# Rope part and mask of the attention scores: two f32r matmuls over joined operands in place of four

## The chip, the cores and the metric

The kernel runs on all 8 cores of one Trainium2 chip. Each core takes one of the 8 batch rows, with no exchange between cores. The metric is the device time of the slowest core, in microseconds.

## The reference

For each batch row: 224 queries of width 1024, normalised, attend to 750 context rows; a second normalised layer with sign weights follows. The part that counts here:

```python
kv_c = kv @ W_kvc                      # 750 x 256
q_nope, q_rope = heads(q_c @ W_uq), rope(heads(q_c @ W_qr))   # 16 heads x 128, 16 heads x 64
k_nope, k_rope = heads(kv_c @ W_uk), rope(kv_c @ W_kr)        # k_rope is shared by the heads
scores = (q_nope . k_nope + q_rope . k_rope) * scale
good = (k_ids <= seg) & (k_ids >= seg - 8)        # 9 keys at most for a query
scores = where(good, scores, -1e30)
out = softmax(scores) @ v @ W_o
```

## The kernel before

Every query sees at most 9 neighbouring keys. So the kernel writes a table of 751 key rows (rope part twice, 2 x 64, then the 256 compressed columns) to memory and gathers from it, by index, the 63 rows that 7 queries need, padded to 64. Two such groups make a tile of 128 gathered rows; there are 16 tiles (NT), and a block is two tiles (BT). The scores of a tile are 128 gathered keys by 224 columns (2 groups x 16 heads x 7 queries). The keys' up-projection is absorbed into the queries, so a key has three blocks of 128 rows: one of rope, two of compressed columns.

Products that need more than one f32r pass are split in a high and a low half: three matmuls, high by high, high by low and low by high.

The stages on TensorE, in order: the table (to 37 us), the compressed queries (to 48), the absorb stage over 8 pairs of heads (to 92), the scores and softmax over 8 blocks (to 135), then values, output projection and the second layer. Each engine takes its instructions in the order of the program; semaphores order the engines among each other.

Absorb stage, for a pair p: TensorE projects rope and nope parts (`query`, L1088), absorbs the pair before (`absorb`, through `three`, L967 to L969) and swaps the rope halves of this pair by a permutation matmul (`swap`, L1098). ScalarE makes the high halves: of the rope part before rotation (L512), of the rotated rope part (`rotated_high`, L503), of a later weight unit (L434), of the nope part (L523) and of the absorbed queries (L530). VectorE makes the low halves (L817, `rotated_low` L795, L827, L835) and rotates: L820 and L808 multiply by cosine and sine, L810 in `rotate` adds. One slot or two of the mask are written in each pair (`window_slot`, L732). The two heads of a pair lie in rows 0 to 63 and 64 to 127 of the rope operand `QR`; for each head the rows of the other head are zero (cleared by GpSimd at the start, L358), so that the keys' rope part, which the table holds twice, meets one head alone. For the last two pairs GpSimd makes three of the four low halves (L406), before it starts the last four gathers (L381).

Score stage, for a tile: `keys_t` transposes the gathered rows (L1070), ScalarE makes the keys' high half (`keys_high`, L497), VectorE the low half (`keys_low`, L787), and `score` sums ten matmuls into one result: a bf16 mask matmul over seven one-hot rows (L1143), six over the compressed blocks (L1150) and three over the rope block (`three`). For a block: ScalarE copies the scores (L551), TensorE turns them (L1164), VectorE takes the maximum (L854) and subtracts it (L856), ScalarE takes exp (L541), VectorE sums (L864) and normalises (L866, L868), TensorE turns back (L1172), ScalarE copies (L562), and two blocks later TensorE multiplies with the gathered rows (`weighted`, L1181), whose halves ScalarE and VectorE make (L567, L872).

Weights come in units through 8 slots by SyncE's queue; a unit is loaded when TensorE has used the unit 8 before it.

Of the kernel before, what the change touches and what calls it, by code (L numbers as in the profile page):

```python
# [19 lines left out]
B, N, D = 8, 224, 1024  # L20
LK = 750
H, HD = 16, 128
# [8 lines left out]
QG = 7  # L31
# [21 lines left out]

# [60 lines left out]
P_OH = P_BM + KG  # L114
PW = P_OH + GPT * ROWS_S


def constants():
# [19 lines left out]
    p[:QG, P_BM:P_BM + KG] = np.where(np.arange(QG)[:, None] == np.arange(KG)[None, :] // WIN, 0.0, NEG)  # L138
    p[np.arange(GPT * ROWS_S) % QG, P_OH + np.arange(GPT * ROWS_S)] = 1.0
    return c, p  # L140


def program(nc, x, ctx, seg, segg, kvc, kr, dq, uq, uk, qr, uv, wo, ff, ffn, bias, cst, pre, out):
# [5 lines left out]
    with es:  # L149
# [8 lines left out]
        def sem(name):  # L158
# [25 lines left out]
        QR = R2R[:, :].rearrange("p (s g h q) -> p s g h q", s=2, g=NGRP, h=H)  # L184
# [14 lines left out]
        PEN = [GF[0:QG, o + PW + NGRP * WIN * i:o + PW + NGRP * WIN * (i + 1)].rearrange("p (g j) -> p g j", j=WIN) for i in range(3)]  # L199
# [51 lines left out]
        ctx_dma = [sem(f"ctx_dma{i}") for i in range(NC)]  # L251
        kr_dma, table_dma, ident_dma = sem("kr_dma"), sem("table_dma"), sem("ident_dma")
# [5 lines left out]
            "clear qr_clear qr_lo_pool pt_clear idx_seg idx_mm idx_chain idx_ready mask_ready perm_ready "  # L258
# [3 lines left out]
            "qc_f nope_hi nope_lo rp_hi rp_lo swap_mm rope_t1 rope_t2 rope_sum qr_hi qr_lo abs_mm ql_hi ql_lo "  # L262
# [30 lines left out]
        def _(sp):  # L293
# [22 lines left out]
            sp.dma_start(SEG_I[0:QG, 1, :], segg).then_inc(pre_dma, 16)  # L316
# [24 lines left out]
        def _(pool):  # L341
# [278 lines left out]
        def _(dve):  # L620
# [44 lines left out]
            def norm_rstd(l):  # L665
# [12 lines left out]
                dve.wait_ge(S["ln_rstd"], l + 1)  # L678


            seg_t, seg_g = SEG_F[0:TQ, 0, 0:NT], SEG_F[0:QG, 1, :]

            def segments():

# [668 lines left out]
```

## Time and profile before

| | us |
|---|---|
| median of 3 runs (the runs: 214.74, 240.64, 244.48) | 240.64 |
| the profiled execution | 214.38 |
| its span on the slowest core (209.6 to 212.4 over the cores) | 212.4 |
| TensorE busy, share of the span | 197.0, 93% |
| VectorE busy | 133.4, 63% |
| ScalarE busy | 108.6, 51% |
| GpSimd busy | 67.3, 32% |

The span runs from the first instruction to the last; the time has some 2 us more around it. Busy shares are means over stages with different limits. Rows of the timeline merge instructions of one line that follow each other (x2, x3): the second number is the stretch from the first's start to the last's end. Line numbers are those of the kernel before.

### The profile page before, as it was taken

To read this page: it belongs to the slowest core of one execution; us is meant where nothing else is said; L and a number is where in the kernel's file an instruction comes from. 1 tells how busy PE (TensorE), PEld (TensorE's weight loads), DVE (VectorE), ACT (ScalarE), POOL (GpSimd) and SP (SyncE) were. 2 spreads that over 40 slices of the span, in tenths; PEclk is the share of its full clock that TensorE was granted. 3 is DMA by queue.
4 is the path that set the end of the run, shared out by engine and by line. 5 is a ranking of instruction groups with operands and counts; after the bars stand their busy time and mean duration, and the time that the engine had idled before them with its cause. 6 is when DMAs were issued, how large, how long until landed. Compare 5 with 4: busy or idle time off the path is not lost.

```text
span 212.4 us, 3655 instructions; the slowest of 8 cores (209.6 to 212.4 us)
## 1 busy us (share of the span) xinstructions
PE 197.0 (93%) x1289; PEld 183.8 (87%) x1289; DVE 133.4 (63%) x295; ACT 108.6 (51%) x232; POOL 67.3 (32%) x75
## 2 busy tenths in 40 slices
PE   1879999999999999979999998999999999799993
PEld 1548888899999999868999988999999998698992
DVE  0000588463699596758778877379345759787495
ACT  0211214442666556744777776367689542725350
POOL 8802423504656476269992000000000000002122
PEclk9999999999999999999999999999999999999998
DMA  5999942355888888775033304465999999300004
GB/s 145 286 304 331 338 158 77 78 146 163 255 229 242 262 231 280 203 193 202 3 100 99 103 1 131 168 170 185 297 288 308 324 352 318 137 0 0 3 24 151
DMA packets 19578, 38.67 MB, mean 182 GB/s; under 512 B 2425, under 2 KB 8296, under 8 KB 19560
## 3 DMA queue, kind: packets, MB, share of 16 engines
q1 hardware_dynamic: 16746, 33.23, 50.6%
q0 software_dynamic: 1024, 3.15, 5.0%
q10 hardware_dynamic: 1790, 2.06, 3.4%
q8 instruction: 10, 0.16, 0.3%
q14 instruction: 8, 0.07, 0.1%
HBM read 36.36 MB, written 2.07 MB: 181 GB/s over the span
## 4 chain that ended last, share of the span: by engine, by line
PE 71%; DMA 11%; DVE 6%; ACT 6%; issue 3%; POOL 1%; ACTq 1%; POOLq 0%
PE ps L1088 10%; PE ps L1232 10%; PE ps L1025 8%; PE ps L1181 6%; PE ps L1233 5%; DMA split_f<-in_ctx 5%; PE ps L1150 4%; PE ps L1054 4%; DMA w_raw<-in_wo 4%; PE ps L967 4%; PE ps L969 4%; PE ps L968 4%; PE ps L1273 2%; PE ps L1070 2%; DMA w_raw<-in_uk 2%
## 5 line engine op out<-in xcount | busy, mean ns | idle before, releaser
L1232 PE MATMUL ps<-heads_split,w_high 128*128 128x448 f32 x128 | 40.8, 377 | 1.6 <-DVE w_low L633 1.6
L434 ACT ACTIVATE w_high<-w_raw 128x512 fp32r<-128x512 f32 x40 | 25.0, 628 | 19.4 <-DMA w_raw<-in_wo 13.2
L1025 PE MATMUL ps<-split_f 128*125 128x256 f32 x96 | 28.8, 445 | 6.3 <-DMA split_f<-in_kvc 4.3
L1233 PE MATMUL ps<-heads_split,w_low 128*128 128x224 f32 x128 | 33.8, 264 | 0.0
L633 DVE TENSOR_TENSOR w_low<-w_raw,w_high 128x512 fp32r<-128x512 f32 x32 | 21.9, 690 | 14.2 <-ACT w_high L434 13.4
L1025 PEld LDWEIGHTS ps<-split_f 128*125 128x125 f32 x96 | 19.6, 218 | 11.3 <-DMA split_f<-in_kvc 4.2
L1088 PE MATMUL ps<-parts,w_raw 128*128 128x224 f32 x144 | 28.6, 353 | 0.0
L416 POOL TENSOR_TENSOR gathered_split<-gathered,gathered_split 128x448 fp32r<-128x448 f32 x2 | 2.5, 1230 | 81.9 <-ACT gathered_split L441 81.9
L1232 PEld LDWEIGHTS ps<-heads_split,w_high 128*128 128x128 f32 x128 | 24.0, 188 | 4.3 <-DVE w_low L633 2.4
L1088 PEld LDWEIGHTS ps<-parts,w_raw 128*128 128x128 f32 x144 | 26.6, 190 | 0.1
L353 POOL TENSOR_TENSOR w_low<-w_raw,w_high 128x512 fp32r<-128x512 f32 x16 | 20.8, 1300 | 18.6 <-ACT w_high L434 18.0
L1233 PEld LDWEIGHTS ps<-heads_split,w_low 128*128 128x128 f32 x128 | 24.4, 191 | 0.0
L754 DVE TENSOR_TENSOR parts<-ps,consts 125x64 f32<-125x64 f32 x12 | 2.1, 220 | 24.6 <-PE ps L1013 24.6
L381 POOL DMA_INDIRECT gathered<-key_table,idx x16 | 15.6, 976 | 3.6 <-issue 2.8
L1273 PE MATMUL ps<-gathered_split,split 128*128 128x224 f32 x128 | 15.1, 276 | 0.3 <-POOL gathered_split L416 0.2
L1273 PEld LDWEIGHTS ps<-gathered_split,split 128*128 128x128 f32 x128 | 14.6, 192 | 0.6 <-POOL gathered_split L416 0.4
L1150 PE MATMUL ps<-split,parts_split 128*128 128x224 f32 x96 | 14.8, 288 | 0.3 <-DVE split L835 0.3
L1181 PE MATMUL ps<-probs_t,gathered 128*128 128x224 f32 x64 | 13.8, 356 | 0.8 <-ACT probs_t L562 0.8
L1150 PEld LDWEIGHTS ps<-split,parts_split 128*128 128x128 f32 x96 | 12.1, 192 | 0.7 <-DVE split L835 0.5
L1181 PEld LDWEIGHTS ps<-probs_t,gathered 128*128 128x128 f32 x64 | 11.4, 190 | 0.9 <-ACT probs_t L562 0.9
L377 POOL TENSOR_TENSOR gathered<-parts 125x64 f32<-125x64 f32 x12 | 5.0, 433 | 22.4 <-DVE parts L754 22.4
L872 DVE TENSOR_TENSOR split<-ps,split 128x448 fp32r<-128x448 f32 x16 | 9.7, 620 | 2.5 <-ACT split L567 1.9
(154 smaller groups left out, 421.7 us busy)
## 6 DMA issues: line engine op xcount, KB each, us to landing
w_raw<-in_wo SPq DMA_DIRECT2D x32, 256.0 KB, 6.2
gathered<-in_ffn SPq DMA_DIRECT2D x8, 512.0 KB, 3.7
split_f<-in_ff SPq DMA_DIRECT2D x8, 512.0 KB, 7.1
w_raw<-in_uq SPq DMA_DIRECT2D x16, 192.0 KB, 3.9
split_f<-in_ctx SPq DMA_DIRECT2D x5, 500.0 KB, 12.9
w_raw<-in_uk SPq DMA_DIRECT2D x8, 256.0 KB, 3.6
w_raw<-in_uv SPq DMA_DIRECT2D x8, 256.0 KB, 3.7
w_raw<-in_dq SPq DMA_DIRECT2D x6, 256.0 KB, 13.4
```

What stands on the lines that cost most here:

```text
L353: pool.tensor_tensor(WLO[:, u % NW, 0:WIDTH[u]], WRAW[:, u % NW, 0:WIDTH[u]], WHI[:, u % NW, 0:WIDTH[u]].bitcast(f32), ALU.subtract).then_ ...
L381: pool.indirect_dma_start(out=G[:, t, :], out_offset=None, in_=table, in_offset=bass.IndirectOffsetOnAxis(ap=IDX[:, t:t + 1], axis=0)).the ...
L434: act.activation(WHI[:, u % NW, 0:WIDTH[u]], WRAW[:, u % NW, 0:WIDTH[u]], ACT.Copy).then_inc(S["w_hi_act"], 1)
L633: dve.tensor_tensor(WLO[:, u % NW, 0:WIDTH[u]], WRAW[:, u % NW, 0:WIDTH[u]], WHI[:, u % NW, 0:WIDTH[u]].bitcast(f32), ALU.subtract).then_i ...
L872: dve.tensor_tensor(CS[:, 1, :, t, :], ps2(pv_bank(t)), CS[:, 0, :, t, :].bitcast(f32), ALU.subtract).then_inc(S["cs_lo"], 1)
L1025: last = pe.matmul(PS[0:CK, 6 + e, 0:KVC], CTX[:, c, CK * k:CK * (k + 1)], KVW[:, k, :], start=(k == 0), stop=(k == KD - 1))
L1088: last = pe.matmul(dst, raw_tile(u, k), QCF[:, k, :], start=(k == 0), stop=(k == KC - 1))
L1150: pe.matmul(dst, KT[:, t % KTR, zk, w, :], queries, start=False, stop=False)
L1181: last = pe.matmul(psn(pv_bank(t), d), G[:, t, 2 * R + 128 * d:2 * R + 128 * (d + 1)], PT[:, t % PTR, :, :, :].rearrange("p h g q -> p (h ...
L1232: pe.matmul(out_, whi, x2, start=first, stop=False)
L1233: return pe.matmul(out_[:, 0:N], wlo, x2[:, 0:N], start=False, stop=final)
L1273: return pe.matmul(psn(ff_bank[m]), w, Y[:, k, z, :], start=(k == 0 and z == 0), stop=(k == KD - 1 and z == 1))
```

## The change

The rope operand of the queries is laid out anew. Both heads of a pair now go to rows 0 to 63. Operand A has the high halves in rows 0 to 63 and the low halves in rows 64 to 127; against the keys' high half, which the table holds twice, one matmul gives high by high and high by low. Operand B has the high halves in rows 0 to 63 again and seven one-hot rows in rows 64 to 70; the other side, `KL`, has the keys' low half in rows 0 to 63 and the mask, now f32r, in rows 64 to 70: one matmul over 71 rows gives low by high and the mask. A score has eight matmuls.

For this the rope's sum is written by two adds of 64 rows into `TURNED` (two buffers, so the sum of a pair waits for the copies of the pair but one before), ScalarE writes the high half twice, VectorE writes the low half of all pairs in one instruction each, and the keys' low half is made by two instructions. GpSimd no longer takes part, nor does it clear the operand; the one-hot rows come from memory through GpSimd's queue, and the constant block is 224 columns narrower. Everything that makes the mask moves from rows 0 to 6 to rows 64 to 70 (those lines are left out here).

```diff
-        QR = R2R[:, :].rearrange("p (s g h q) -> p s g h q", s=2, g=NGRP, h=H)
+        QR_A, QR_B = (R2R[:, H * N * i:H * N * (i + 1)].rearrange("p (g h q) -> p g h q", g=NGRP, h=H) for i in range(2))
+        LOWER, UPPER, MASKED, K_B = slice(0, R), slice(R, 2 * R), slice(R, R + QG), slice(0, R + QG)
...
-        MV = sb("mask", [128, NGRP * KG], bf16)
+        KL = sb("rope_low_mask", [128, NT, 128], f32r)
+        TURNED = sb("turned", [128, 2, 2, N])
-        OH = sb("query_onehot", [128, GPT * ROWS_S], bf16)
...
-            pool.memset(R2R[:, :].bitcast(f32), 0.0).then_inc(S["qr_clear"], 1)
-            pool.memset(MV[:, :], 0.0).then_inc(S["clear"], 1)
-            pool.memset(OH[:, :], 0.0).then_inc(S["clear"], 1)
+            pool.dma_start(R2R[MASKED, H * N:2 * H * N], hot.bitcast(f32r)).then_inc(hot_dma, 16)
...
-            for t in range(G_EARLY):
-                pool.wait_ge(g_dma[t], 16)
-            for i, q in enumerate(range(PAIRS - 2, PAIRS)):
-                pool.wait_ge(S["qr_hi"], q + 1)
-                for e in range(2 if q < PAIRS - 1 else 1):
-                    half = slice(R * e, R * (e + 1))
-                    turned = QR[half, :, :, 2 * q + e, :]
-                    pool.tensor_tensor(turned[:, 1, :, :], TMP[half, 1, :].rearrange(grouped, q=QG), turned[:, 0, :, :].bitcast(f32),
-                                       ALU.subtract).then_inc(S["qr_lo_pool"], 1)
-                    pool.wait_ge(S["qr_lo_pool"], 2 * i + e + 1)
-            pool.wait_ge(S["mask_ready"], 1)
             for t in range(G_EARLY, NT):
                 gather(t)
...
             def rotated_high(q):
                 act.wait_ge(S["rope_sum"], q + 1)
-                for e in range(2):
-                    half = slice(R * e, R * (e + 1))
-                    ins = act.activation(QR[half, 0, :, 2 * q + e, :], TMP[half, 1, :].rearrange(grouped, q=QG), ACT.Copy)
-                ins.then_inc(S["qr_hi"], 1)
+                source = TURNED[LOWER, q % 2, :, :].rearrange("p e (g q) -> p g e q", q=QG)
+                act.activation(QR_A[LOWER, :, 2 * q:2 * q + 2, :], source, ACT.Copy).then_inc(S["qr_hi"], 1)
+                act.activation(QR_B[LOWER, :, 2 * q:2 * q + 2, :], source, ACT.Copy).then_inc(S["qr_b"], 1)
...
-                slots = MV[0:QG, :].rearrange("p (g k) -> p g k", k=KG)
+                slots = KL[MASKED, :, :].rearrange("p t (g k) -> p (t g) k", k=KG)
...
-                    dve.memset(slots[:, :, QG * WIN:KG], NEG)
-                    dve.tensor_copy(OH[0:QG, :], PRE[0:QG, P_OH:P_OH + GPT * ROWS_S]).then_inc(S["mask_ready"], 1)
+                    dve.memset(slots[:, :, QG * WIN:KG].bitcast(f32), NEG).then_inc(S["mask_ready"], 1)
...
             def keys_low(t):
 
                 dve.wait_ge(S["kt_hi"], t + 1)
-                dve.tensor_tensor(KT[:, t % KTR, 1, :, :], turned_keys(t), KT[:, t % KTR, 0, :, :].bitcast(f32),
+                dve.tensor_tensor(KL[LOWER, t, :], turned_keys(t)[LOWER, 0, :], KT[LOWER, t % KTR, 0, 0, :].bitcast(f32), ALU.subtract)
+                dve.tensor_tensor(KT[:, t % KTR, 1, 1:1 + KV, :], turned_keys(t)[:, 1:1 + KV, :], KT[:, t % KTR, 0, 1:1 + KV, :].bitcast(f32),
                                   ALU.subtract).then_inc(S["kt_lo"], 1)
 
             def rotated_low(q):
                 dve.wait_ge(S["qr_hi"], q + 1)
-                for e in range(2) if q < PAIRS - 1 else (1,):
-                    half = slice(R * e, R * (e + 1))
-                    turned = QR[half, :, :, 2 * q + e, :]
-                    ins = dve.tensor_tensor(turned[:, 1, :, :], TMP[half, 1, :].rearrange(grouped, q=QG), turned[:, 0, :, :].bitcast(f32),
-                                            ALU.subtract)
-                ins.then_inc(S["qr_lo"], 1)
+                dve.tensor_tensor(QR_A[UPPER, :, 2 * q:2 * q + 2, :], TURNED[LOWER, q % 2, :, :].rearrange("p e (g q) -> p g e q", q=QG),
+                                  QR_A[LOWER, :, 2 * q:2 * q + 2, :].bitcast(f32), ALU.subtract).then_inc(S["qr_lo"], 1)
 
             def rotate(p):
 
-                if p == 0:
-                    dve.wait_ge(S["qr_clear"], 1)
-                elif p < PAIRS - 1:
-                    dve.wait_ge(S["qr_lo"], p)
-                else:
-                    dve.wait_ge(S["qr_lo_pool"], 2)
                 dve.wait_ge(S["swap_mm"], p + 1)
...
-                dve.tensor_tensor(TMP[:, 1, :], TMP[:, 0, :], TMP[:, 1, :], ALU.add).then_inc(S["rope_sum"], 1)
+                if p >= 2:
+                    dve.wait_ge(S["qr_b"], p - 1)
+                    dve.wait_ge(S["qr_lo"], p - 1)
+                for e in range(2):
+                    half = slice(R * e, R * (e + 1))
+                    ins = dve.tensor_tensor(TURNED[LOWER, p % 2, e, :], TMP[half, 0, :], TMP[half, 1, :], ALU.add)
+                ins.then_inc(S["rope_sum"], 1)
...
-                if 0 <= q < PAIRS - 2:
+                if 0 <= q < PAIRS - 1:
                     rotated_low(q)
...
-                pe.matmul(dst, MV[:, 128 * t:128 * (t + 1)], OH[:, :], start=True, stop=False)
...
-                        pe.matmul(dst, KT[:, t % KTR, zk, w, :], queries, start=False, stop=False)
+                        pe.matmul(dst, KT[:, t % KTR, zk, w, :], queries, start=(zk == zq == 0 and w == 1), stop=False)
                 if t == 0:
-                    pe.wait_ge(S["qr_lo"], PAIRS - 1)
-                    pe.wait_ge(S["qr_lo_pool"], 3)
-                rotated = [QR[:, z, GPT * t:GPT * (t + 1), :, :].rearrange("p g h q -> p (g h q)") for z in range(2)]
-                last = three(dst, KT[:, t % KTR, 0, 0, :], KT[:, t % KTR, 1, 0, :], *rotated, False, True)
+                    pe.wait_ge(S["qr_lo"], PAIRS)
+                    pe.wait_ge(S["qr_b"], PAIRS)
+                    pe.wait_ge(hot_dma, 16)
+                rotated, masked = (z[rows, GPT * t:GPT * (t + 1), :, :].rearrange("p g h q -> p (g h q)")
+                                   for z, rows in ((QR_A, slice(0, 2 * R)), (QR_B, K_B)))
+                pe.matmul(dst, KT[:, t % KTR, 0, 0, :], rotated, start=False, stop=False)
+                last = pe.matmul(dst, KL[K_B, t, :], masked, start=False, stop=True)
                 last.then_inc(S["s_mm"], 1)
```

## Rows read from the trace of the kernel before

**Rows 1.** The page's first line: the span.

```profile
span 212.4 us, 3655 instructions; the slowest of 8 cores (209.6 to 212.4 us)
```

**Rows 2.** Busy time by stretch: us; each engine's busy time (instructions); granted clock; DMA share; GB/s.

```profile
95.00:125.00 30.00, 29.11 (x234) 28.47 (x235) 23.91 (x54) 21.33 (x53) 17.16 (x18) 1.00 0.29 96
```

**Rows 3.** Timeline (start, length, engine, line) of TensorE: projections of pairs 4 and 5.

```profile
66.85 3.58 PE L1088 MATMUL ps<-parts,w_raw 128*128 128x224 f32 x18
...
71.83 3.57 PE L1088 MATMUL ps<-parts,w_raw 128*128 128x224 f32 x18
```

**Rows 4.** Timeline: one turn of the VectorE and ScalarE loop, absorb stage.

```profile
75.10 0.39 DVE L810 TENSOR_TENSOR tmp<-tmp 128x224 f32<-128x224 f32 x1
...
75.41 0.40 DVE L732 TENSOR_TENSOR mask<-window,block_mask 7x288 bf16<-7x288 bf16 x1
...
75.53 0.83 ACT L503 ACTIVATE heads_split<-tmp 64x224 fp32r<-64x224 f32 x2 [1.31 <-DVE tmp L810]
...
76.38 0.63 ACT L434 ACTIVATE w_high<-w_raw 128x512 fp32r<-128x512 f32 x1
...
76.91 0.53 ACT L523 ACTIVATE parts_split<-ps 128x448 fp32r<-128x448 f32 x1
...
77.47 0.62 DVE L827 TENSOR_TENSOR parts_split<-ps,parts_split 128x448 fp32r<-128x448 f32 x1 [0.29 <-ACT parts_split L523]
...
78.01 1.15 DVE L835 TENSOR_TENSOR split<-ps,split 128x448 fp32r<-128x448 f32 x2
...
79.49 0.39 DVE L810 TENSOR_TENSOR tmp<-tmp 128x224 f32<-128x224 f32 x1
```

**Rows 5.** Timeline: waits for weight loads, and the end of the absorb stage.

```profile
71.99 0.63 ACT L434 ACTIVATE w_high<-w_raw 128x512 fp32r<-128x512 f32 x1 [2.21 <-DMA w_raw<-in_uk]
...
81.00 0.63 ACT L434 ACTIVATE w_high<-w_raw 128x512 fp32r<-128x512 f32 x1 [0.27 <-DMA w_raw<-in_uk]
...
82.04 0.63 ACT L434 ACTIVATE w_high<-w_raw 128x512 fp32r<-128x512 f32 x1 [0.40 <-DMA w_raw<-in_uk]
...
87.77 0.34 PE L967 MATMUL ps<-parts_split,w_high 128*128 128x224 f32 x1 [0.23 <-DVE parts_split L827]
...
88.33 0.39 DVE L808 TENSOR_TENSOR tmp<-ps,consts 128x224 f32<-128x224 f32 x1 [0.17 <-POOL heads_split L406]
...
90.06 1.14 DVE L835 TENSOR_TENSOR split<-ps,split 128x448 fp32r<-128x448 f32 x2
...
91.30 0.84 POOL L406 TENSOR_TENSOR heads_split<-tmp,heads_split 64x224 fp32r<-64x224 f32 x1 [3.01 <-ACT heads_split L503]
...
92.28 0.34 PE L967 MATMUL ps<-heads_split,parts_split 128*128 128x224 f32 x1 [0.54 <-POOL heads_split L406]
```

**Rows 6.** Timeline: one block of the score stage, on three engines.

```profile
105.06 0.55 DVE L787 TENSOR_TENSOR parts_split<-ps,parts_split 128x384 fp32r<-128x384 f32 x1
...
105.92 0.26 PE L1143 MATMUL ps<-query_onehot,mask 128*128 128x224 bf16 x1
...
106.57 0.42 ACT L541 ACTIVATE parts<-parts 112x256 f32<-112x256 f32 x1
...
107.02 0.42 DVE L864 TENSOR_REDUCE stat<-parts 112x4 f32<-112x256 f32 x1 [0.63 <-ACT parts L541]
...
107.03 1.68 PE L1181 MATMUL ps<-probs_t,gathered 128*128 128x224 f32 x8
...
108.03 0.55 DVE L787 TENSOR_TENSOR parts_split<-ps,parts_split 128x384 fp32r<-128x384 f32 x1
...
108.70 1.25 DVE L872 TENSOR_TENSOR split<-ps,split 128x448 fp32r<-128x448 f32 x2
...
109.86 0.55 DVE L787 TENSOR_TENSOR parts_split<-ps,parts_split 128x384 fp32r<-128x384 f32 x1
```

**Rows 7.** Chain of work in order of time, and the page's DMA queues: the start.

```profile
2.14 9.93 DMA split_f<-in_ctx
...
q0 software_dynamic: 1024, 3.15, 5.0%
```

More of the change, by code:

```diff
@@ L113 @@
 P_BM = P_J9 + WIN
-P_OH = P_BM + KG
-PW = P_OH + GPT * ROWS_S
+PW = P_BM + KG
 def constants():
@@ L137, in constants, with program @@
     p[:, P_J9:P_J9 + WIN] = np.arange(WIN) - LOOKBACK
[L138 to L143, printed above, removed]
+    p[R:R + QG, P_BM:P_BM + KG] = np.where(np.arange(QG)[:, None] == np.arange(KG)[None, :] // WIN, 0.0, NEG)
+    hot = (np.arange(H * N) % QG == np.arange(QG)[:, None]).astype(np.float32)
+    return c, p, hot
+def program(nc, x, ctx, seg, segg, kvc, kr, dq, uq, uk, qr, uv, wo, ff, ffn, bias, cst, pre, hot, out):
     f32, f32r, i32, bf16 = mybir.dt.float32, mybir.dt.float32r, mybir.dt.int32, mybir.dt.bfloat16
@@ L198, in program @@
         PRE = GF[:, o:o + PW]
-        PEN = [GF[0:QG, o + PW + NGRP * WIN * i:o + PW + NGRP * WIN * (i + 1)].rearrange("p (g j) -> p g j", j=WIN) for i in range(3)]
+        PEN = [GF[MASKED, o + PW + NGRP * WIN * i:o + PW + NGRP * WIN * (i + 1)].rearrange("p (g j) -> p g j", j=WIN) for i in range(3)]
         assert NT * TW <= (KD - 2) * D and o + PW + 3 * NGRP * WIN <= GATH_N
@@ L251, in program @@
         ctx_dma = [sem(f"ctx_dma{i}") for i in range(NC)]
+        hot_dma = sem("hot_dma")
         kr_dma, table_dma, ident_dma = sem("kr_dma"), sem("table_dma"), sem("ident_dma")
@@ L678, in norm_rstd @@
                 dve.wait_ge(S["ln_rstd"], l + 1)
-            seg_t, seg_g = SEG_F[0:TQ, 0, 0:NT], SEG_F[0:QG, 1, :]
+            seg_t, seg_g = SEG_F[0:TQ, 0, 0:NT], SEG_F[MASKED, 1, :]
             def segments():
@@ L705, in window_mask @@
             def window_mask(part):
-                a_, b_ = IDX_T[0:QG, 3, :], IDX_T[0:QG, 4, :]
+                a_, b_ = IDX_T[MASKED, 3, :], IDX_T[MASKED, 4, :]
                 k_, g_, h_ = PEN
@@ L714, in window_mask @@
                     chain(dve.tensor_tensor(k_, seg_g[:, :, None].to_broadcast(rep),
-                                            PRE[0:QG, P_J9:P_J9 + WIN][:, None, :].to_broadcast(rep), ALU.add))
+                                            PRE[MASKED, P_J9:P_J9 + WIN][:, None, :].to_broadcast(rep), ALU.add))
                     chain(dve.tensor_scalar(g_, k_, 0.0, None, ALU.is_ge))
@@ L721, in window_mask @@
                     chain(dve.tensor_tensor(g_, g_, a_[:, :, None].to_broadcast(rep), ALU.subtract))
-                    chain(dve.tensor_scalar(WINDOW[0:QG, :, :], g_, -NEG, None, ALU.mult))
-                    chain(dve.tensor_copy(BLOCK[0:QG, :], PRE[0:QG, P_BM:P_BM + QG * WIN]))
+                    chain(dve.tensor_scalar(WINDOW[MASKED, :, :], g_, -NEG, None, ALU.mult))
+                    chain(dve.tensor_copy(BLOCK[MASKED, :], PRE[MASKED, P_BM:P_BM + QG * WIN]))
             def window_slot(q):
-                slots = MV[0:QG, :].rearrange("p (g k) -> p g k", k=KG)
+                slots = KL[MASKED, :, :].rearrange("p t (g k) -> p (t g) k", k=KG)
                 if q < QG:
                     rep = [QG, NGRP, WIN]
-                    block_mask = BLOCK[0:QG, WIN * q:WIN * (q + 1)]
-                    dve.wait_ge(S["clear"], 2)
-                    dve.tensor_tensor(slots[:, :, WIN * q:WIN * (q + 1)], WINDOW[0:QG, :, :], block_mask[:, None, :].to_broadcast(rep), ALU.add)
-                else:
-                    dve.memset(slots[:, :, QG * WIN:KG], NEG)
-                    dve.tensor_copy(OH[0:QG, :], PRE[0:QG, P_OH:P_OH + GPT * ROWS_S]).then_inc(S["mask_ready"], 1)
+                    block_mask = BLOCK[MASKED, WIN * q:WIN * (q + 1)]
+                    dve.tensor_tensor(slots[:, :, WIN * q:WIN * (q + 1)], WINDOW[MASKED, :, :], block_mask[:, None, :].to_broadcast(rep), ALU.add)
+                else:
+                    dve.memset(slots[:, :, QG * WIN:KG].bitcast(f32), NEG).then_inc(S["mask_ready"], 1)
             def x_sums():
@@ L1331 @@
     shared["bias"] = a["ffn_bias"].reshape(KD, 128).T
-    shared["cst"], shared["pre"] = constants()
+    shared["cst"], shared["pre"], shared["hot"] = constants()
     shared = {k: np.ascontiguousarray(v) for k, v in shared.items()}
```

8 lines of the change are left out of this document (4 added, 4 removed).

## The prediction

> **What bounds the kernel now.** I read the page first, then the busy time by stretches, then the timeline engine by engine in the two stages that the change touches. All of it is one execution: a span of 212.4 us [rows 1], 214.38 us as a time, so 1.98 us lie around the span. The median of the three runs, 240.64 us, is 12% above it and the lowest, 214.74 us, 0.2%; the trace explains only an execution like its own, and the forecast is for such a one.
>
> Between 95 and 125 us TensorE is busy 29.11 of 30 us at a granted clock of 1.00 [rows 2]. That suggests that each matmul taken out is won. The reader is to see in the timelines that this is not so: in both stages a second loop runs almost as long as TensorE's.
>
> The absorb stage (48 to 92 us) has one period for each pair of heads. TensorE's period is 71.83 - 66.85 = 4.98 us [rows 3]. Beside it runs a loop of VectorE and ScalarE: the rope sum (L810, 75.10), ScalarE's two copies of it (L503, 75.53), a weight copy (L434), the high half of the next pair's queries (L523, 76.91), VectorE's low half of it (L827, 77.47), two absorbed low halves (L835), and the next rope sum at 79.49 [rows 4]. That is 79.49 - 75.10 = 4.39 us, since both engines take their instructions in order. It has 0.59 us of slack, and is held back where ScalarE waits for a weight load: 2.21 us at 71.99, 0.27 at 81.00 and 0.40 at 82.04 [rows 5].
>
> The score stage (92 to 127 us) has a period of two tiles: 109.86 - 105.06 = 4.80 us [rows 6]. TensorE does not wait in it. But VectorE's loop (keys' low half, maximum, subtract, ScalarE's exp, sum, normalise, keys' low half, two sums' low halves) waits only 0.63 us for exp, and about 0.21 us ahead of L872 at 108.70: L787 ends at 108.03 + 0.55 = 108.58, 0.12 us before, and VectorE's neighbours overlap by about 0.09 us where nothing waits (two L835 take 1.15 us, one L827 of the same size 0.62 [rows 4]).
>
> **The change part by part.**
>
> *Two matmuls fewer for a tile.* The ten matmuls of a score take 107.03 - 105.92 = 1.11 us, 0.111 each [rows 6]. Two go: 0.22 us a tile, 0.44 us a period, 16 x 0.22 = 3.55 us in all. I take a matmul over 71 rows at the price of one over 128; no row shows one, the lower end is that price too (the columns are the same) and the upper one a second slot, 0.11 a tile.
>
> *What of this is gained.* The VectorE loop has to follow. Of its 0.63 us, exp takes 0.42 and two hand-overs about 0.10, so 0.11 can go, and the 0.21: 4.80 - 0.32 = 4.48 us. The low half of the keys becomes two instructions of 128 and 256 columns. L787 takes 0.55 us for 384 columns [rows 6] and L827 0.62 for 448 [rows 4], 1.09 ns a column: 0.27 + 0.41 = 0.68 us, 0.13 more than now. With the overlap of 0.09 it is 0.04, so the bounds are 0.04 and 0.13 a tile; I take 0.08, the middle. The loop is then 4.64 us, above TensorE's 4.36, and a period gains 0.16 us, not 0.44. Five such periods give 0.8 us. The first four tiles stand before that loop closes; their 4 x 0.22 = 0.89 us is shared with ScalarE's copies between them, and I take 0.55. The stage: -1.35 us, bounds -0.6 (the split costs all) and -3.4 (TensorE alone decides).
>
> A rule speaks against the split: the Trainium skill, "VectorE: DVE Perf Modes", section on the TRN2 errata, says that a VectorE instruction pays a fixed cost each time, and gives an fp32 two-tensor add as N + 151 cycles at 0.96 GHz. For one instruction the rows agree: L810, with 224 columns, has 0.39 us against 0.391 by the rule. As an estimate from that page the split costs 151 cycles, 0.157 us, a tile; the sum by it is the third rival's.
>
> *The rope's sum.* One add over 128 rows (0.39 us, L810) becomes two over 64, because both heads now go to rows 0 to 63. Time follows columns, not rows: 64 x 224 copies or adds are as long as 128 x 224 ones. The follower of L810 starts 0.31 us after it, so the second add costs 0.31 to 0.39 us; I take 0.35. No row shows an add that reads rows 64 to 127 and writes rows 0 to 63; the upper bound is in the second rival.
>
> *ScalarE's copies.* Two of 64 x 224 (0.83 us together, 0.415 each [rows 4]) become two of 64 x 448, since the high halves are wanted in both operands. With L434 at 0.63 us for 512 columns, a column costs 0.215 / 288 = 0.75 ns, so 0.58 us each: +0.33 us for the pair, and I take 0.35; bounds 0.24 (with an overlap of 0.09) and 0.43 (at L434's whole 0.63).
>
> *Their sum in the loop.* 4.39 + 0.35 + 0.35 = 5.09 us, longer than TensorE's 4.98. The load that ends ScalarE's wait at 71.99 is issued after TensorE's matmuls, so the 2.21 us of wait there swallow what was late till then. From there three crossings remain: +0.70, +1.40 less the 0.27 and 0.40 us that ScalarE waited for the last two loads (81.00 and 82.04), so +0.73 at 82.57, and +1.43 at the high half for the last pair. TensorE waits for that pair at 87.77 [rows 5], and so starts its absorbing 1.4 us later.
>
> *The end of the stage.* There GpSimd's three low halves leave the path: L406 runs 91.30 to 92.14 and TensorE starts at 92.28. In place of it VectorE does all: its two L835 end at 91.20, now 1.43 + 0.35 (second add) + 0.08 (split) - 0.17 (its wait for GpSimd at 88.3) later, at 92.89 [rows 5]; then one low half of 64 x 448, 0.62 us like L827, and TensorE starts at 93.55 instead of 92.28: +1.27 us, I take +1.25. Bounds: 0.3, if the adds and copies overlap as their neighbours do and ScalarE's loads land later as well, and 2.5, if nothing is swallowed.
>
> *Costed at nothing.* The low half of q in rows 64 to 127 is one instruction for two (0.62 against 0.8 us) and hides in the 0.29 us wait of L827. The seven mask writes (L732, 0.40 us at 75.41) become four-byte ones; they stand between the rope's sum and that same wait; uncovered, one costs up to its length again, 0.4 us. The cast of the one-hot goes. GpSimd's gathers of the last four tiles start sooner, and nobody wants them sooner.
>
> *The start.* GpSimd's memsets of the start are waited for only by VectorE's first rope part, long after; taking them out gains nothing. In their place a transfer of 7 rows x 14.3 KB goes out through GpSimd's queue, during the load that ends at 2.14 + 9.93 = 12.07 us and lets TensorE go on [rows 7]. Queue 0 moved 3.15 MB in 5.0% of 16 engines' span, 18.5 GB/s an engine, so one row holds an engine 0.77 us. Bounds 0 and 0.8, taken 0.4.
>
> *Sum.* +0.4 + 1.25 - 1.35 = +0.3 us; 214.38 + 0.3 = 214.7 us. What follows at 135 us keeps the shift, since each later weight load is issued when TensorE frees its slot.
>
> **The rivals.**
>
> 1. *TensorE alone decides in the score stage, and the absorb loop keeps its slack.* For it: no wait of TensorE from 104 to 123 us. Against: VectorE's loop of 4.48 us before the split. 0.2 + 0.5 - 2.9 = -2.2: 212.2 us.
>
> 2. *Slower: VectorE is slow where input and output lie in different halves of the rows.* Place: the second rope add and the low half of q. The nearest row of a dear 64 x 224 instruction is GpSimd's 0.84 us, 0.45 above VectorE's 0.39. Then the loop is 5.54 us, three crossings are 3.45 us late less 0.67, and 0.45 more comes at the end: 3.2 us, and about 0.5 us more of the periods ahead of 71.99. 214.38 + 0.4 + 3.7 - 1.35 = 217.1 us. It is slower by over 2% once the loop takes about 6 us. For: no such row before. Against: nothing else in the rows makes a lane's place dear.
>
> 3. *The split takes the score stage's gain.* At 0.157 us a tile VectorE's loop is 4.48 + 0.31 = 4.79 us, so the five periods give nothing: 214.7 + 0.75 = 215.4 us. This is the fixed-cost rule of the Trainium skill's page above as a mechanism of this kernel; the 0.13 of the durations speaks for it, the overlap of neighbours against.
>
> 4. *The matmuls are not saved*: 71 rows cost two slots. 214.7 + 0.9 (half of the 1.8 us, by the loop) = 215.6 us.
>
> **How the numbers follow.** Forecast 0.47, rival 1 0.18, rival 2 0.18, rival 3 0.13, rival 4 0.04. The forecast's own range, 213.6 to 215.4, is narrower than the whole; 212.2 to 217.6 takes in rivals 1, 3 and 4 nearly whole and most of 2. A measurement of this kernel can tell about 2% from no change, 4.3 us. The gain has a ceiling of 3.55 us of matmuls and 0.5 us of GpSimd's wait, so faster by over 2% is 0.03; of rival 2 a part, and what I have not seen, make slower by over 2% 0.08; within 2% 0.89.
>
> **What would show it.** The score's stretch from its first matmul to the next group 0.89 us long, but a period of 4.6 to 4.7 us with TensorE waiting for VectorE; the rope sums 5.0 to 5.1 us apart; the first rope matmul of the scores at about 93.9 us; TensorE going on at 12.1 to 12.9 us. The prediction is wrong if the score period falls below 4.5 us (rival 1), if a rope add or low half takes over 0.7 us (rival 2), or if the two instructions of the keys' low half take over 0.15 us more than the one.

## The result and the profile after

The changed kernel takes 217.8 us, the median of four runs (217.24 to 218.69). Its ratio to the kernel before is 1.0151, with a 95% interval of 1.0091 to 1.0212: about 1.5% slower, where the forecast was 214.7 us and its range ended at 217.6. (Two of the four runs of before beside it, 240.64 and 244.48 us, were disturbed and are left out; the others took 214.54 and 214.74.) The profiled execution took 217.97 us, with a span of 216.2 us on core 3.

From the page of the changed kernel, the span [rows 1 before] and the granted clock over the 40 slices:

```profile
span 216.2 us, 3594 instructions; the slowest of 8 cores (211.4 to 216.2 us)
...
PEclk9999999999999999956999999999999999999999
```

Busy time by stretch on the same core, with the columns of [rows 2]:

```profile
85.00:90.00 5.00, 3.54 (x26) 3.06 (x24) 4.58 (x10) 3.29 (x9) 4.04 (x5) 1.00 0.78 246
90.00:95.00 5.00, 4.71 (x23) 4.55 (x24) 4.92 (x10) 3.26 (x7) 4.84 (x6) 0.59 0.68 208
95.00:100.00 5.00, 5.00 (x24) 4.64 (x22) 2.71 (x8) 1.26 (x3) 4.76 (x6) 0.50 0.58 200
100.00:105.00 5.00, 4.36 (x34) 3.81 (x33) 3.43 (x8) 2.91 (x8) 4.84 (x6) 0.89 0.00 0
105.00:110.00 5.00, 4.99 (x40) 4.76 (x40) 4.35 (x13) 3.60 (x9) 1.71 (x2) 1.00 0.00 0
```

The eighth value is the granted clock. Before, it was 1.00 in these stretches on every core; after, it falls to 0.50, the lower of TensorE's two levels (1.2 GHz), for some us on all eight. In 95 to 100 us TensorE is busy throughout and does 24 matmuls; in 105 to 110 it does 40.

Timelines of the changed kernel, core 3, as in [rows 4 to 6]. VectorE: two rope sums of the regular absorb stage (L790), the last pair, and keys' low halves a period apart in the score stage (L771, L772).

```profile
74.81 0.78 DVE L790 TENSOR_TENSOR turned<-tmp 64x224 f32<-64x224 f32 x2
...
79.74 0.78 DVE L790 TENSOR_TENSOR turned<-tmp 64x224 f32<-64x224 f32 x2
...
90.97 2.04 DVE L790 TENSOR_TENSOR turned<-tmp 64x224 f32<-64x224 f32 x2
93.04 0.63 DVE L816 TENSOR_TENSOR split<-ps,split 128x448 fp32r<-128x448 f32 x1
...
95.28 0.62 DVE L777 TENSOR_TENSOR heads_split<-turned,heads_split 64x448 fp32r<-64x448 f32 x1
...
110.05 0.27 DVE L771 TENSOR_TENSOR rope_low_mask<-ps,parts_split 64x128 fp32r<-64x128 f32 x1
110.24 0.41 DVE L772 TENSOR_TENSOR parts_split<-ps,parts_split 128x256 fp32r<-128x256 f32 x1
...
114.68 0.27 DVE L771 TENSOR_TENSOR rope_low_mask<-ps,parts_split 64x128 fp32r<-64x128 f32 x1
```

GpSimd in the same stretch: the last gather (L379), then the high (L350) and low (L353) halves of uv's first weights.

```profile
89.80 0.95 POOL L379 DMA_INDIRECT gathered<-key_table,idx  x1 [0.27 <-issue]
90.74 0.63 POOL L350 CAST w_high<-w_raw 128x512 fp32r<-128x512 f32 x1
91.45 1.31 POOL L353 TENSOR_TENSOR w_low<-w_raw,w_high 128x512 fp32r<-128x512 f32 x1
92.71 0.77 POOL L350 CAST w_high<-w_raw 128x512 fp32r<-128x512 f32 x1
...
95.49 1.55 POOL L353 TENSOR_TENSOR w_low<-w_raw,w_high 128x512 fp32r<-128x512 f32 x1
```

In the kernel before (core 7) the same halves began only in the score stage, and met a multiplication of VectorE's softmax there (L868, 0.42 us alone):

```profile
97.00 0.63 POOL L350 CAST w_high<-w_raw 128x512 fp32r<-128x512 f32 x1
...
98.41 0.86 DVE L868 TENSOR_TENSOR parts<-parts,stat 112x256 f32<-112x256 f32 x1
```

TensorE: its two waits for the last pair, the first two score tiles at the lower clock, and one at the full clock.

```profile
88.76 0.46 PE L1079 MATMUL ps<-parts_split,perm 128*128 128x224 f32 x2 [1.33 <-DVE parts_split L798]
...
90.26 0.34 PE L948 MATMUL ps<-parts_split,w_high 128*128 128x224 f32 x1 [0.39 <-issue]
...
95.95 0.55 PE L1136 MATMUL ps<-heads_split,parts_split 128*128 128x224 f32 x1
...
97.65 1.60 PE L1129 MATMUL ps<-split,parts_split 128*128 128x224 f32 x6
...
114.66 0.91 PE L1129 MATMUL ps<-split,parts_split 128*128 128x224 f32 x6
115.41 0.28 PE L1136 MATMUL ps<-heads_split,parts_split 128*128 128x224 f32 x1
115.52 0.27 PE L1137 MATMUL ps<-heads_split,rope_low_mask 71*128 71x224 f32 x1
115.63 1.68 PE L1163 MATMUL ps<-probs_t,gathered 128*128 128x224 f32 x8
```

What the reader is to see: the regular parts do what was forecast (sums 79.74 - 74.81 = 4.93 us apart, period 114.68 - 110.05 = 4.63 us, eight score matmuls in 115.63 - 114.66 = 0.97 us). In the last pair the two adds take 2.04 us instead of 0.78, while GpSimd works on uv (on the sixteen cores of two executions 1.28 to 2.13 us, 1.90 in the mean); L816, right behind and with one source in PSUM, has its usual length. At the next meeting it is GpSimd that loses: L777 has its usual 0.62 us, and L353 beside it takes 1.55 us instead of 1.28. Later, the first tiles' matmuls come 0.21 us apart instead of 0.11.

The core that ends last differs from execution to execution, so the stages are compared by means over the eight cores. They are worked out from each core's timeline, in us; the boundaries are the first query matmul, the start of the last pair's last stretch of query matmuls (one row of the timeline, 3.6 us long), the first rope matmul of the scores and the first matmul of the value stage. "Low" counts the cores whose granted clock fell between 85 and 110 us.

| kernel | start | absorb | to first rope | scores | rest | span | low |
|---|---|---|---|---|---|---|---|
| before, two executions | 46.71 | 34.09 | 11.03 | 43.54 | 76.19 | 211.55 | 0 of 16 |
| after, two executions | 47.28 | 34.49 | 13.00 | 43.30 | 76.46 | 214.51 | 16 of 16 |
| after, GpSimd held | 47.43 | 34.39 | 12.15 | 42.38 | 76.88 | 213.25 | 2 of 8 |
| before, GpSimd set free | 46.31 | 34.26 | 12.94 | 44.42 | 76.68 | 214.61 | 4 of 8 |
| the same, held | 46.81 | 34.49 | 11.74 | 43.93 | 76.60 | 213.57 | 2 of 8 |

The change costs 2.0 us between that last stretch of queries and the first rope matmul, and returns 0.24 us in the score stage. Cores of one execution start 2 to 4 us apart, so differences of the first column under 1 us say little; and the profiled execution of the held kernel, the table's third line, took 217.8 us where the median of its runs is 216.9.

### The profile page after: what moved, and what is told of

Read it like the earlier page. It is cut to its first block, busy times and chain, and to the rows that moved or that the text cites. A ratio compares the mean times of both kernels' runs of the same rounds, so it can differ in the third digit from the quotient of the medians.

```text
span 216.2 us, 3594 instructions; the slowest of 8 cores (211.4 to 216.2 us)
## 1 busy us (share of the span) xinstructions
PE 197.2 (91%) x1257; PEld 183.0 (85%) x1257; DVE 140.5 (65%) x313; ACT 109.8 (51%) x232; POOL 58.1 (27%) x70
## 4 chain that ended last, share of the span: by engine, by line
PE 54%; DVE 18%; DMA 13%; ACT 7%; issue 5%; SPq 1%; POOL 1%; ACTq 0%
PE ps L1214 8%; PE ps L1069 8%; PE ps L1006 6%; DMA split_f<-in_ctx 5%; PE ps L1035 4%; DMA w_raw<-in_uk 4%; PE ps L1215 4%; DMA w_raw<-in_wo 3%; PE ps L948 3%; PE ps L950 3%; PE ps L949 3%; DVE split L853 2%; PE ps L1255 2%; PE ps L1163 2%; PE ps L955 2%
## 5 line engine op out<-in xcount | busy, mean ns | idle before, releaser
L1006 PE MATMUL ps<-split_f 128*125 128x256 f32 x96 | 25.8, 410 | 8.6 <-DMA split_f<-in_kvc 8.0
L1006 PEld LDWEIGHTS ps<-split_f 128*125 128x125 f32 x96 | 17.8, 199 | 12.6 <-DMA split_f<-in_kvc 8.0
L353 POOL TENSOR_TENSOR w_low<-w_raw,w_high 128x512 fp32r<-128x512 f32 x16 | 21.3, 1334 | 20.0 <-ACT w_high L421 19.4
L379 POOL DMA_INDIRECT gathered<-key_table,idx x16 | 15.9, 997 | 3.5 <-issue 2.7
L1129 PE MATMUL ps<-split,parts_split 128*128 128x224 f32 x96 | 16.3, 308 | 0.0
L1129 PEld LDWEIGHTS ps<-split,parts_split 128*128 128x128 f32 x96 | 13.5, 211 | 0.4 <-DVE parts_split L772 0.2
```

The source lines that it names most:

```text
L353: pool.tensor_tensor(WLO[:, u % NW, 0:WIDTH[u]], WRAW[:, u % NW, 0:WIDTH[u]], WHI[:, u % NW, 0:WIDTH[u]].bitcast(f32), ALU.subtract).then_ ...
L379: pool.indirect_dma_start(out=G[:, t, :], out_offset=None, in_=table, in_offset=bass.IndirectOffsetOnAxis(ap=IDX[:, t:t + 1], axis=0)).the ...
L1006: last = pe.matmul(PS[0:CK, 6 + e, 0:KVC], CTX[:, c, CK * k:CK * (k + 1)], KVW[:, k, :], start=(k == 0), stop=(k == KD - 1))
L1129: pe.matmul(dst, KT[:, t % KTR, zk, w, :], queries, start=(zk == zq == 0 and w == 1), stop=False)
```

## The experiments

**Holding GpSimd back.** The changed kernel once more, and with one wait:

```diff
             for t in range(G_EARLY, NT):
                 gather(t)
+            pool.wait_ge(S["qr_lo"], PAIRS)
             split(len(UNITS))
```

> The changed kernel once more, beside the others of this group on one chip. Theory: again 1.2 to 1.8% slower than the kernel before, with VectorE's adds of the last pair at 2 us together on most cores and TensorE's granted clock at 0.5 for some us behind 90 us on most cores. Rival (the loss belonged to one chip or one execution): within 0.5% of the kernel before, clock near 1.0.

> The changed kernel with one wait more: GpSimd starts the halves of uv's first weight sets (its cast and its subtraction) only when the last low half of the query's rope part is made. Theory (GpSimd, set free by the change, runs these weight halves at 86 to 91 us and blocks VectorE's two adds of the last pair): the two adds take their usual 0.4 us each, 0.78 together instead of 2.0, the first rope matmul comes about 1.4 us sooner (92.6 instead of 94.0 us in the mean over the cores), and the profiled time is about 216.5 us if TensorE's clock still falls to half there, about 215.3 if it holds. Rival 1 (the adds wait for something else, such as the rope sums): they still take 2 us together and the time stays at 217.9. Rival 2 (the longer VectorE loop alone drops the clock): the adds are short, the granted clock still falls to 0.5 in 90 to 100 us, and the time is 216.5 or more.

Measured: after again 1.0156 [1.0093, 1.0219]; held 1.002 [0.998, 1.006], each against the kernel before on its own chip. One wait more takes 1.4%, about 2.9 us, off the time. Timeline of the held kernel, core 3: VectorE's adds of the last pair, GpSimd's first uv half, TensorE's first rope matmul (L1137) after its wait for the last low half.

```profile
89.22 0.78 DVE L791 TENSOR_TENSOR turned<-tmp 64x224 f32<-64x224 f32 x2
...
92.96 0.61 POOL L350 CAST w_high<-w_raw 128x512 fp32r<-128x512 f32 x1 [3.96 <-DVE heads_split L778]
...
92.95 0.38 PE L1137 MATMUL ps<-heads_split,parts_split 128*128 128x224 f32 x1 [0.17 <-DVE heads_split L778]
```

The adds have their 0.78 us back, on all eight cores, and the clock holds on six. So rival 1 falls, and rival 2 as the main cause; the loss does not belong to one chip. On cores 1 and 6 the clock fell all the same, at 90.76 and 91.14 us, before their adds began (90.99 and 91.47 us). The expected 1.4 us at the first rope matmul came out as 0.85 in the mean: these two cores have 13.55 and 12.94 us, the others 11.3 to 12.4. The kernel with paired key halves further down, the same up to this point, has 11.40 us in the mean, 1.6 less than after; so executions of held kernels differ here by nearly as much as the effect.

**The same on the kernel before.** GpSimd's low halves and its waits go; VectorE makes them all. Nothing else of the change is in it. The second kernel adds the wait.

```diff
-            for t in range(G_EARLY):
-                pool.wait_ge(g_dma[t], 16)
-            for i, q in enumerate(range(PAIRS - 2, PAIRS)):
...
-            pool.wait_ge(S["mask_ready"], 1)
...
-                for e in range(2) if q < PAIRS - 1 else (1,):
+                for e in range(2):
```

> The kernel before with one part of the change alone: GpSimd makes no low half of the query's rope part and its waits for that are gone; VectorE makes all of them, with the matmuls, the adds and the layout of before. Theory (freeing GpSimd is what cost): GpSimd's cast and subtraction for uv's first sets run from 86 to 91 us instead of from 97 us and block VectorE's operations on two SBUF sources (the add and the low halves of the last pair), the first rope matmul comes 1 to 2 us later than before, the granted clock falls, and the kernel is 0.5 to 1.2% slower than before (216 to 217.3 where before takes 214.7). Rival (freeing GpSimd costs nothing, the loss is in the new VectorE instructions): VectorE has three subtractions of 0.4 us more at the end, GpSimd's 0.84 us at the end is gone, and the time is within 0.3% of before.

> The same with the one wait that holds GpSimd's halves for uv's weights until VectorE has made the last low half. Theory: the two-source operations of the last pair take their usual 0.4 us, the clock holds, and the time is within 0.3% of the kernel before. Rival (the three further subtractions on VectorE are what costs): as slow as without the wait.

Measured: 1.0127 [1.0046, 1.0208] without the wait, 1.0045 [1.0007, 1.0082] with it. VectorE's two last low halves (both sources in SBUF), core 2, in the first kernel, and what GpSimd does meanwhile:

```profile
91.89 2.08 DVE L784 TENSOR_TENSOR heads_split<-tmp,heads_split 64x224 fp32r<-64x224 f32 x2 [0.56 <-ACT heads_split L492]
...
91.74 1.26 POOL L353 TENSOR_TENSOR w_low<-w_raw,w_high 128x512 fp32r<-128x512 f32 x1
92.94 0.78 POOL L350 CAST w_high<-w_raw 128x512 fp32r<-128x512 f32 x1
```

and in the kernel with the wait:

```profile
93.91 0.79 DVE L785 TENSOR_TENSOR heads_split<-tmp,heads_split 64x224 fp32r<-64x224 f32 x2 [0.49 <-ACT heads_split L493]
```

On the eight cores they take 1.42 to 2.08 us without the wait and 0.79 with it. On the four cores of the first kernel whose clock did not fall, the stretch to the first rope matmul is still 12.5 us instead of 11.03, and their score stage is that of before (43.4 us). The slowdown comes with this part alone, without any new layout. The intervals of the two kernels overlap, so that the wait undoes it rests on the lengths of these instructions as much as on the times. The remaining 0.45% is above the expected 0.3%; VectorE's further subtractions (0.7 us more up to the first rope matmul) and the fall of the clock on two cores (score stages of 44.9 and 45.9 us) are not separated.

**The clock.** Fillers that nobody reads, ahead of the last swap and absorb matmuls and of the scores, without and with the wait; and the held kernel without the fillers it always had (WARM0 from 8 to 0).

```diff
+                    if p == PAIRS - 1:
+                        warm(10, 0)
                     swap(p)
...
+                if p == PAIRS - 1:
+                    warm(4, b + 2)
...
-WARM0 = 8
+WARM0 = 14
...
+                    warm(6, 4)
```

> The changed kernel with filler matmuls that TensorE issues where it would wait: 10 ahead of the last pair's swap matmuls, 4 ahead of its wait for the nope low half, 14 instead of 8 in the gap ahead of the scores and 6 more behind those; their results are read by nobody. GpSimd is left as in the changed kernel. Theory: the clock stays at 1.0 from 90 to 105 us, the first score matmuls come 0.11 us apart instead of 0.21, the score stage takes 42.2 us instead of 43.4, the adds of the last pair are still blocked (2.0 us together), and the time is about 216.7. Rival (the half clock is not made by the idle gaps): the clock still falls and the time is 217.9 or more, as the fillers take TensorE's time.

> Both edits: GpSimd held back from uv's weight halves until the last low half is made, and the filler matmuls. Theory: the two savings add, 1.4 us at the end of the absorb stage and 1.2 us in the score stage, so about 215.3 us, level with the kernel before (214.7), and near what the sum of the prediction gave without the two missing terms. Rival (the two are one effect, so that only one of them is to be had): 216.5.

> The changed kernel with GpSimd held back, and without the 8 filler matmuls that it has always issued between the last absorb matmul and the first score matmul. Theory (TensorE's clock falls where it idles too long there, and that fall, not the matmuls, is what the score stage lost): the granted clock falls to 0.5 behind 90 us on most of the 8 cores (on 2 of 8 with the fillers), the first two score tiles take 5 us or more on these instead of 3.9, and the time is 0.3 to 0.8% above the kernel with the fillers. Rival (the clock does not hang on this gap): as with the fillers.

Measured: 1.0082 [1.0038, 1.0125] with fillers alone, 1.0039 [0.9995, 1.0083] with both, 1.0063 [1.0029, 1.0098] held and without fillers; the clock fell on 6, 2 and 4 of 8 cores. More fillers did not hold it, so both expectations missed: alone the time is near the one expected (216.7 against 214.7 us is 1.009), but with the clock down on six cores and the first rope matmul 1.2 us later than after, and their interval overlaps that of the changed kernel; beside the wait they gain nothing. Taking the fillers away settles nothing: the theory wanted most of the 8 cores, and 4 against 2 of one execution each, with overlapping intervals of the times, neither shows nor refutes it.

The added fillers also met something that I can't explain: with both, on core 5, VectorE stood idle for 1.41 us ahead of the sine product of the last pair, which started 2.85 us after the end of the swap matmuls for which alone it waits (89.81 and 92.66 us). The trace's record of semaphores has the swap's signal at 92.63 us, 2.82 us behind the matmul's end on record; on cores 4, 6 and 7 it comes 1.9 to 2.2 us behind, with fillers alone 1.2 and 2.4 us on cores 4 and 7, and in the kernels without these fillers at most 0.3 us, where it is on record. So VectorE was told late; why is open, and these two kernels are no clean test of the clock.

What the fall costs is seen better inside one execution, below. What makes it fall stays open: on 13 of the 16 cores of the two executions it came after the blocked adds, but on three, core 3 above among them (90.86 and 90.97 us), it began before these adds did, behind TensorE's waits of 1.33 and 0.39 us for the last pair. These waits alone do not do it either: core 4 of the held kernel has 1.33 and 0.40 us in the same place, and its clock held.

**VectorE's loop in the score stage.** The held kernel without the rope low half of the keys: its rows are zero (GpSimd clears them at the start; those lines are left out), so the scores lack the product of high query half and low key half of the rope part.

```diff
-                dve.tensor_tensor(KL[LOWER, t, :], turned_keys(t)[LOWER, 0, :], ...)
```

> The changed kernel with GpSimd held back, and without the rope low half of the keys (VectorE's 64-row subtraction of each key tile, 0.27 us): those rows are zero, so the scores lack the product of the high query half with the low key half of the rope part. Theory (VectorE's loop sets the score stage's period of 4.63 us): the period falls by 0.27 us to TensorE's own 4.36, and the time by about 2 us against the same kernel with these subtractions. Rival (the period is set by TensorE or by ScalarE's copies): it stays at 4.6 us and the time does not move.

Measured: 0.9996 [0.9964, 1.0027]. The period is 4.37 us from the fifth tile on, and the score stage 40.60 us on seven cores, 42.38 in the mean of the held kernel. There the periods from the fifth tile on are 4.37, 4.37, 5.26, 4.63 and 4.63 us (core 0, from the starts of every second score). So VectorE sets the last three, as the prediction had it, and TensorE the two ahead of them. Of the 2 us expected the times show 0.8 (216.11 against 216.90 us), with overlapping intervals. On the eighth core the clock fell, and it shows the price. Busy time by stretch, core 6 and then core 7:

```profile
95.00:100.00 5.00, 4.16 (x35) 3.61 (x34) 3.09 (x9) 3.27 (x9) 4.79 (x6) 1.00 0.45 125
...
95.00:100.00 5.00, 4.66 (x31) 4.41 (x29) 1.74 (x5) 2.18 (x5) 4.84 (x6) 0.71 0.58 165
```

The eighth value is the granted clock. Core 7's score stage takes 42.20 us instead of 40.60: 1.6 us for the same kernel in the same execution.

**Two other ways to shorten VectorE's queue.** The keys' low halves of two tiles in two instructions instead of four, on the held kernel (TensorE's waits for them, changed with it, are left out); and, on the changed kernel, the last pair's low half on GpSimd.

```diff
+                if t % 2:
+                    b = (t - 1) % KTR
+                    dve.tensor_tensor(KL[LOWER, t - 1:t + 1, :], pair[LOWER, :, 0, :], KT[LOWER, b:b + 2, 0, 0, :].bitcast(f32), ...)
```

> The changed kernel with GpSimd held back, and with the keys' low halves of two tiles made in two VectorE instructions instead of four (64x256 and 128x512 elements, from tile 2 on). By the durations of the smaller ones these take about 0.4 and 0.68 us, so VectorE's loop of the score stage falls from 4.63 to about 4.35 us. Theory (VectorE sets the period in the later part of the stage): the period falls to TensorE's 4.37 us throughout, the score stage from 42.3 to 40.6 or 41.2 us, and the kernel is 0.3 to 0.7% faster than before the change. Rival (the low halves of the first tile of a pair, now later, make TensorE wait): the period stays at 4.6 us or grows, and the kernel is level with or slower than the one with the wait alone.

> The changed kernel with the low half of the last pair alone (64x448) given to GpSimd, which also keeps GpSimd from uv's weights until then. VectorE drops its last subtraction of 0.62 us; GpSimd's takes 1.3 to 1.6 us (two of 64x224 took 1.35 before) but starts about 1.6 us earlier, while VectorE works on sources in PSUM. Theory (the path to the first rope matmul ends with VectorE's queue): that matmul comes 0.4 to 0.7 us sooner than with the wait alone, and the time is 0.2 to 0.3% below the changed kernel with the wait, level with the kernel before (0.998 to 1.002). Rival (GpSimd's subtraction blocks VectorE or ends later than VectorE's would): 0.3% or more above the changed kernel with the wait.

Measured: 1.0322 [1.0275, 1.037] and 1.0051 [1.0015, 1.0086]. The pair's instructions have the forecast lengths (0.41 and 0.67 us), but the rival holds. Timeline of the first of these kernels, core 5, TensorE's transpose of the next keys:

```profile
109.36 0.52 PE L1066 MATMUL ps<-consts,gathered 128*128 128x128 f32 x3 [0.69 <-DVE parts_split L787]
...
114.62 0.52 PE L1066 MATMUL ps<-consts,gathered 128*128 128x128 f32 x3 [0.70 <-DVE parts_split L787]
```

It waits in every period until the pair is read out of its two banks; the period is 5.26 us. In the second, GpSimd takes 1.11 us but begins only when ScalarE's copy comes, and TensorE waits for VectorE's absorbed low halves anyway: nothing gained.

**A version out of it.** GpSimd takes the last step of the softmax and spreads uv's halves, one unit behind each block.

```diff
+            for n in range(NB):
+                pool.wait_ge(S["sm_rec"], n + 1)
+                pool.tensor_tensor(sm, sm, STAT[0:ROWS_S, n % 2, 1, :][:, :, None].to_broadcast(...), ALU.mult)...
+                split(at("uv", min(n, PAIRS - 1)))
             split(len(UNITS))
```

> The changed kernel with the last step of each softmax block, the multiplication of the probabilities by the reciprocal sums (112x256, both sources in SBUF, 0.43 us on VectorE, 0.76 and 1.20 us where GpSimd's weight halves run), given to GpSimd, and with one uv unit's halves behind each of these instead of all eight at once; the first comes only at the second score block, so GpSimd is also held back from the end of the absorb stage. By 128x512 in 1.28 us it takes GpSimd about 0.65 us. Theory (GpSimd's halves block VectorE only at instructions with two SBUF sources, and VectorE sets the period): the adds of the last pair take 0.78 us, VectorE's loop falls from 4.63 to about 4.2 us, TensorE sets the period with 4.37 us throughout, the period of 5.26 us that the held kernel has is gone, the score stage takes 40.6 to 41 us instead of 42.4, and the time is 0.5 to 0.8% below the kernel that is only held back, level with or a little below the kernel before (0.994 to 1.000). Rival (GpSimd's multiplication, behind a half of 1.9 us, comes late and TensorE waits for the probabilities): score stage at 42.4 us or more and the kernel slower than the one only held back.

Measured: 0.9981 [0.994, 1.0022], level with before, 0.4% below the kernel only held, with overlapping intervals. In the held kernel that multiplication (both sources in SBUF) is blocked as the adds were, core 5:

```profile
108.37 1.20 DVE L850 TENSOR_TENSOR parts<-parts,stat 112x256 f32<-112x256 f32 x1
113.62 0.42 DVE L850 TENSOR_TENSOR parts<-parts,stat 112x256 f32<-112x256 f32 x1
```

That goes with the one period of 5.26 us (on cores 1 and 6, where no multiplication took 1.20 us, it is missing), and it is gone; the score stage takes 41.5 us on seven cores. The last blocks keep 4.63 us although VectorE has less to do: it now waits 0.48 and 0.56 us for ScalarE in each period. 40.6 us was not reached.

**Before, on a chip of the later groups.**

> The kernel before, profiled on the chip of this group, so that its stages stand beside those of the experiments on a like chip. If the 0.7 us by which the absorb stage (first query matmul to last) is longer in all kernels since the change belongs to the chip, it shows 34.4 us here too; if it belongs to the change, 33.7.

Measured: 34.46 us in the mean for the absorb stage, with one core at 37.0 (the others 33.6 to 34.4, 34.1 in the mean). So a part of the 0.7 us belongs to the execution, but not all: after, the projections of the pairs 3 and 4 start 5.1 to 5.3 and 5.04 us behind those of the pair before, where before nearly all are 4.97 us apart. That is 0.2 to 0.4 us, and the rope sums are 5.04 us apart there. The table's first line is the mean of this execution and the one of [rows 1].

## Why the prediction was wrong

| step | forecast | after | held |
|---|---|---|---|
| start | +0.4 | +0.6 | +0.7 |
| absorb stage to first rope matmul | +1.25 | +2.4 | +1.4 |
| score stage | -1.35 | -0.2 | -1.2 |
| rest | 0 | +0.3 | +0.7 |

(Differences from the table's first line; absorb is the sum of two columns.)

*The step that failed* stands under "Costed at nothing": "GpSimd's gathers of the last four tiles start sooner, and nobody wants them sooner". The gathers did no harm. What stands behind them in GpSimd's queue did: uv's halves came some 7 us sooner (at 89.7 instead of 96.6 us in the mean) and met VectorE's adds where these were on the path. The adds of the last pair, forecast at their usual length, took 1.1 us more in the mean, and the stage up to the first rope matmul came out 1.15 us above its forecast. Before, the halves met VectorE's multiplications in the score stage and can have cost little there: on core 2 of [rows 1] the one at 106.05 us took 1.32 us instead of 0.42, and the score's period stayed at 4.81 us. I followed what GpSimd's leaving takes away from the end of the stage, and not what its queue brings there instead. That is shown twice: one wait takes the 1.5% down to 0.2%, and the same part alone makes the old kernel 1.3% slower.

The traces give the mechanism as this: where VectorE's instructions with both sources in SBUF met GpSimd's halves, the two did not run side by side. Either VectorE's stretch (the pairs of L790 and L784 to 2.04 and 2.08 us from 0.78, L850 to 1.20 from 0.42), or GpSimd's do (L353 to 1.55 us from 1.28, beside L777); VectorE's with one source in PSUM (L816, at most 0.63 us on the sixteen cores) are not touched. On the four cores where the adds lost least (1.28 to 1.40 us), L777 took 1.24 to 1.26 us, and L353 kept its length there. The Trainium skill, "SBUF — State Buffer", section on the two separate sides of SBUF, says the same as a rule: VectorE and GpSimd share a port pair as an exclusive lock, which a VectorE instruction with two SBUF inputs needs against a GpSimd instruction that reads SBUF; the one that starts first has it to its end, and "the other fully blocks". By that the second add would start when L353 ends, at 92.76 us on core 3, and with its 0.39 us end at 93.15; it ended at 93.01, so the trace agrees to about 0.15 us. The rope adds were such instructions before, too; GpSimd's own waits had kept the two apart.

*A term that was missing*: the clock. Nothing in the sum allowed for a fall; on the cores where it fell before or in the first tiles the scores lost up to 1.6 us, and so the stage returned 0.24 us of the 1.35 forecast. This and the adds' 1.1 us are the two largest terms by which the result lies above the forecast.

*Right*: the absorb loop (4.93 to 5.04 us against 5.09); the split of the keys' low half (0.27 + 0.41 us); VectorE's period of the score stage with 4.63 us (4.64) and TensorE's with 4.37 (4.36). The score stage's gain, 1.2 us once the clock holds, is right in size but partly by luck: of the five periods that were to gain 0.16 us each, in the held kernel two gained 0.44 as TensorE set them, one lost 0.45, one came as forecast, and the last, 4.48 us before, lost 0.15; the first four tiles gained 0.8 us where 0.55 was taken. The start cannot be read from these runs: its +0.6 us lies within the scatter of the cores.

*The rivals.* 1 holds in part: TensorE decides in two of the five periods, below the 4.5 us that was named as its sign, and not in the last ones. 2 came out near in time (217.1), and its sign came too (the second add of the last pair took 1.37 us), but not its mechanism: held, an add from rows 64 to 127 to rows 0 to 63 takes 0.39 us, and one half to another 0.62 for 448 columns. 3 fell: the period did fall to 4.63 us; its two instructions, which read PSUM, overlap (the second starts at 110.24 us, the first ends at 110.32), so that 0.157 us a tile are not paid. The rope's two adds, with both sources in SBUF, do not: they take 0.78 us, 0.39 for the second where 0.35 was taken, and one subtraction of as many columns takes 0.62. 4 fell: the 71-row matmul's pitch is 0.11 us (115.52 to 115.63).

*Not settled*: why the clock falls on one core and not on another, why signals came late behind the added fillers, and the 0.3 to 0.7 us of the rest, which all these kernels show, those without the new layout too.

## What to carry to other kernels

When an engine is taken off the path, look at what its queue does next, and lay that beside the instructions of the other engines on the path: freed work moves up. In this kernel GpSimd's elementwise work belongs beside VectorE instructions that read PSUM, or where VectorE is off the path, and a single wait that keeps it there was worth more than the work saved. Where matmuls are taken out of a loop beside which VectorE's runs almost as long, expect the difference of the two loops, not the matmuls, and look at each period by itself.

## What was not expected

The clock: on core 3 it fell behind waits of TensorE of 1.33 and 0.39 us, and a like fall cost another core 1.6 us in its score stage (42.20 against 40.60 us). Filler matmuls did not reliably prevent it, and with those added TensorE's signals reached VectorE up to 2.8 us late, for a reason that no row shows.

GpSimd loses by the meeting as well: beside VectorE's adds its cast takes 0.77 us (0.61 alone, in the held kernel).
